# A Mamba layer's front on one core: GpSimd takes two blocks at a time, u of block 0 and the mean's matmul move back

## The chip, the cores and the metric

The kernel runs on one core of a Trainium2 chip. The metric is the device time of one execution in microseconds (us); lower is better. Five engines work side by side, each through its own list of instructions: TensorE (PE in the profile; its weight loads are PEld), VectorE (DVE), ScalarE (ACT), GpSimd (POOL) and SyncE (SP), which here issues the DMA transfers. They wait for each other by semaphores that are written out by hand.

## The reference

Two layers on an image tensor of 2 x 512 x 64 x 64; the change touches only the first half of the first one. Cut to what matters:

```python
xf = gn(x).reshape(B, C, -1).transpose(0, 2, 1)             # 2 x 4096 tokens x 512
xn = (xf - mu) * rsqrt(var + EPS) * ln_w + ln_b
xin, z = split(xn @ in_proj_w.T, 2, axis=-1)                # 1024 channels each
u = silu(conv1d(xin, conv_w) + conv_b)                      # 4 taps, per channel
dt, Bm, Cm = split(u @ x_proj_w.T)
delta = softplus(dt @ dt_proj_w.T + dt_proj_b)
y = selective_scan(u, delta, A, Bm, Cm, D_skip) * silu(z)   # uses delta * u
x = x + (y @ out_proj_w.T)                                  # end of layer 0
x = x + memory_layer(gn(x), m)                              # layer 1: softmax over 1024 slots
```

softplus is written as max(d, 0) + log(1 + exp(-|d|)), with a correction of the logarithm.

## The kernel before

The program runs in phases: a setup, the **front** (all of layer 0 up to delta, delta * u, u and z, which it spills to memory), the scan, and layer 1. The diff lies in the front, `front()`.

The front works on 16 **chunks** g of 512 tokens: 8 of the first image (first batch, b = 0), 8 of the second (b = 1). In each chunk the 1024 channels are 8 **blocks** m of 128; a block is a tile of 128 partitions x 512 columns. Every engine has a function `main(b, j, after, first)` that is its list for one chunk; `chunks()` runs it over the chunks. A list also does part of the work of the neighbouring chunks: the last part of chunk g - 1 (delta), and the layer norm of chunk g + 1.

- **TensorE** projects x and z of the 8 blocks (`project`, 12 matmuls each: values are split in a high and a low part), x_proj (`project_x`, which takes u block by block, L590), then delta's projection (`project_dt`, L582, "the dt matmuls"), in two halves of four blocks: the first after x of block 0 of the next chunk, the second after z of block 2. The layer norm's sums over partitions are matmuls too: `mean` (L535) and `var` (L539). Four PSUM banks `mm` take the projections in turn; a bank is free again when its readers are done (`bank_free`), so x of block 3 waits until the first dt block of the second half has been read.
- **ScalarE** copies x out of PSUM with its history (`keep_x`, L428 to L435), gives u (`silu_u`, L444) and z (`silu_z`, L450), takes |d| (`absolute`, L457), exp and log of four blocks at once (L462, L468), copies dt (`copy_dt`, L473) and squares for the variance (`square`, L412).
- **VectorE** takes the positive part of d (`positive`, L708), convolves a block (`conv`, L695 and L699), rounds exp(-|d|) against 1 for the correction (`rounded`, L714), and does the layer norm of chunk g + 1: the group norm's scale and shift of the four k tiles (L654, here called the normalisations), an add of halves to 1024 and then to 512 columns (`add_blocks`, L646 and L648; once for the values, once for the squares), centring (L668), the reciprocal of sd (L672), the product with it (L676), and the split of xn in high casts and low differences (L683, L686). In the first batch it also takes statistics of the second (L740).
- **GpSimd** finishes delta and du of chunk g - 1, four instructions a block: the log less the rounded value, plus the exact one, plus the positive part (delta), times u (du). Its blocks 0 to 3 can start when the first half's log and rounding are done (`s_ln`, `s_r`), blocks 4 to 7 when the second half's are.
- **SyncE** loads x and spills z, u, delta and du.

The tile `du` also holds the log, and `u` of block m is overwritten by `silu_u` of the next chunk; so `silu_u(g, m)` waits for GpSimd's product of that block (`s_du`). `conv(g, m)` for m = 2 and up waits for u of block m - 2 (two accumulators). So GpSimd's progress holds ScalarE's u, and u holds x_proj, the copy of dt, and the next chunk's dt matmuls, exp and log. Nothing else sets the order: it is that of the lists.

Of the kernel before, what the change touches and what calls it, by code (L numbers as in the profile page):

```python
# [24 lines left out]
ALU = mybir.AluOpType  # L25
# [12 lines left out]
KD = DI // P  # L38
# [174 lines left out]
def front(nc, keep, d):  # L213
# [16 lines left out]
    with ExitStack() as ctx:  # L230
# [7 lines left out]
        u = w.sb("u", [P, KD, T])  # L238
        z = w.sb("z", [P, 4, T])
        delta = w.sb("delta", [P, KD, T])  # L240
# [142 lines left out]
        @block.gpsimd  # L383
        def _(pool):
            def main(b, j, after, first):
                if after(1) is None:
                    return
                g = b * NJ + j
                for m in range(KD):
                    n = KD * g + m  # L390
                    pool.wait_ge(s_r, 2 * g + m // 4 + 1)
                    pool.wait_ge(s_ln, 2 * g + m // 4 + 1)
                    nc.gpsimd.tensor_tensor(du[:, m, :], du[:, m, :], r[:, m % 4, :], ALU.subtract).then_inc(s_c1, 1)  # L393
                    pool.wait_ge(s_c1, n + 5)
                    nc.gpsimd.tensor_tensor(du[:, m, :], du[:, m, :], e[:, m, :], ALU.add).then_inc(s_c2, 1)
                    pool.wait_ge(s_rl, n + 1 + KD)
                    pool.wait_ge(s_c2, n + 1 + KD)
                    nc.gpsimd.tensor_tensor(delta[:, m, :], delta[:, m, :], du[:, m, :], ALU.add).then_inc(s_dl, 1)
                    pool.wait_ge(s_dl, n + 1)
                    nc.gpsimd.tensor_tensor(du[:, m, :], u[:, m, :], delta[:, m, :], ALU.mult).then_inc(s_du, 1)  # L400

            pool.sem_inc(s_c1, 4)
            pool.sem_inc(s_c2, KD)
            pool.sem_inc(s_du, KD)
            chunks(pool, main)

        @block.scalar
        def _(act):
# [29 lines left out]
            def silu_u(g, m):  # L438
                n = KD * g + m
                act.wait_ge(s_cv, n + 5)  # L440
                act.wait_ge(s_du, n + 1)
                if m % 4 == 0:
                    act.wait_ge(st_u[m // 4], 16 * g + 16)
                nc.scalar.activation(u[:, m, :], acc[:, m % 2, :], ACT.Silu).then_inc(s_u, 1)  # L444
# [30 lines left out]
            def main(b, j, after, first):  # L475
                g = b * NJ + j
                ends = after(1) is None or after(1)[0] != b
                if not first:
                    copy_dt(g - 1)
                keep_x(g, 0, ends)  # L480
                if not first:
                    for m in range(4):
                        absolute(g - 1, m)
                    exp(g - 1, 0)
                    log(g - 1, 0)
                silu_z(g, 0)
                keep_x(g, 1, ends)
                silu_z(g, 1)
                if after(1) and ends:
                    group_root()  # L490
                keep_x(g, 2, ends)
                silu_u(g, 0)
                silu_z(g, 2)
                if not first:
                    for m in range(4, KD):
                        absolute(g - 1, m)
                if b == 0 and not first:
                    act.wait_ge(s_bn, KC * (g + 1))
                if after(1):
                    square(g + 1)  # L500
                if not first:
                    exp(g - 1, 1)
                    log(g - 1, 1)
                silu_u(g, 1)
                for m in range(3, KD):
                    keep_x(g, m, ends)
                    silu_z(g, m)
                    silu_u(g, m - 1)
                    if m == 4 and after(1):
                        root(g + 1)  # L510
                silu_u(g, KD - 1)
# [19 lines left out]
        def _(pe):  # L531
# [61 lines left out]
            def main(b, j, after, first):  # L593
                g = b * NJ + j
                if not first:
                    project_x(g - 1)
                project(g, "x", 0, first)
                if not first:
                    pe.wait_ge(s_dt, g + 1)
                    project_dt(g - 1, 0, 4)  # L600
                project(g, "z", 0, first)
                project(g, "x", 1, first)
                if after(1) and after(1)[0] != b:
                    group_mean(g)
                project(g, "z", 1, first)
                if after(1) and after(1)[0] != b:
                    group_var()
                project(g, "x", 2, first)
                if after(1):
                    mean(g + 1)  # L610
                project(g, "z", 2, first)
                if not first:
                    project_dt(g - 1, 4, KD)
                for m in range(3, KD):
                    project(g, "x", m, first)
                    project(g, "z", m, first)
                    if m == 4 and after(1):
                        var(g + 1)
# [1371 lines left out]
```

## Time and profile before

| | |
|---|---|
| three runs | 4823.06, 4826.04, 4826.55 us; median 4826.04 |
| the profiled execution | 4830.83 us, span 4829.1 |
| busy in the span | PE 94%, DVE 85%, ACT 61%, POOL 70% |
| the front's beat | about 65 us a chunk |
| GpSimd in the front | L393, L395, L398, L400, 120 instructions each |
| GpSimd idle ahead of L393 | 373.3 us, for ScalarE's log (L468) |

A row of a timeline gives the start in us from the start of the span, the duration of the whole row in us (several instructions of one kind in a row are merged, with their count at the end), the engine, the line, the operation, what it writes and reads, and in brackets the idle time just before with what ended it. The duration of an instruction holds the time that it is blocked after it has been issued. A row of TensorE counts each matmul of 32-bit values as two passes.

### The profile page before, as it was taken

The numbers are of one execution on the slowest core, as the hardware profiler recorded it, in microseconds if no ns is written. First come the engines' busy times: TensorE is split into PE (matmuls) and PEld (weight loads), VectorE is DVE, ScalarE is ACT, GpSimd is POOL, SyncE is SP. The second block draws the span as 40 slices with busy tenths as digits, with TensorE's granted clock in tenths as the row PEclk, the third lists the DMA queues.
The fourth block names the chain that finished last, engine by engine and source line by source line (L and its number), as shares of the span: only waits on it lengthen the run. The fifth ranks groups of instructions, "written<-read, shape, count | busy, mean of one in ns | idle before, by whom it ended". The sixth has DMA issues, their size and how long they took to land. (4 is left out here: it accounts for less than half of the span.)

```text
span 4829.1 us, 120025 instructions
## 1 busy us (share of the span) xinstructions
PE 4546.0 (94%) x47164; PEld 2990.0 (62%) x47164; DVE 4099.6 (85%) x4361; ACT 2968.9 (61%) x6018; POOL 3365.3 (70%) x1679
## 2 busy tenths in 40 slices
PE   6999899995899999999999999999999899999999
PEld 5666666663555555555555555555555688888787
DVE  6888888877999999999999999999998677777332
ACT  2666666665777777777777777677765445553211
POOL 0666677664999999999999999999997222222000
PEclk9999999997999999999999999999999999999999
DMA  4344434335233323332333323332332111111453
GB/s 170 135 154 175 162 131 145 137 135 176 77 99 98 98 79 100 98 99 78 100 98 98 98 83 102 93 98 88 100 99 78 55 70 79 79 78 79 196 204 139
DMA packets 195579, 538.39 MB, mean 111 GB/s; under 512 B 15904, under 2 KB 15920, under 8 KB 186016
## 3 DMA queue, kind: packets, MB, share of 16 engines
q1 hardware_dynamic: 190144, 482.41, 30.2%
q0 software_dynamic: 4960, 49.25, 2.6%
q8 instruction: 346, 5.67, 0.5%
q14 instruction: 129, 1.06, 0.1%
HBM read 329.22 MB, written 202.38 MB: 110 GB/s over the span
## 5 line engine op out<-in xcount | busy, mean ns | idle before, releaser
L1047 POOL TENSOR_TENSOR sc_hc<-sc_hc,sc_c_rep 128x1024 f32<-128x1024 f32 x1024 | 2389.1, 2376 | 144.7 <-ACT sc_state L1060 115.7
L1242 DVE TENSOR_TENSOR_SCAN sc_hc<-l_m,sc_state,sc_ring 128x512 f32<-128x512 f32 x2048 | 2424.3, 1273 | 30.1 <-PE sc_ring L1169 24.4
L1092 ACT ACTIVATE l_m<-l1s_v,l_neg_a 128x512 f32<-128x512 f32 x2048 | 1351.4, 707 | 5.8 <-DMA l1s_v<-spill 5.4
L1169 PEld LDWEIGHTS sc_ring<-sc_diag,l1s_iota 64*64 64x64 f32 x32768 | 900.2, 133 | 474.6 <-issue 472.7
L1169 PE MATMUL sc_ring<-sc_diag,l1s_iota 64*64 64x128 f32 x32768 | 1045.9, 274 | 58.5 <-DVE sc_hc L1242 44.5
L1179 PE MATMUL sc_y_ps<-sc_hc,sc_fold 128*64 128x512 f32 x4096 | 937.4, 600 | 0.0
L1060 ACT ACTIVATE sc_state<-sc_hc 128x2 f32<-128x2 f32 x1024 | 207.0, 202 | 632.3 <-DVE sc_hc L1242 631.2
L1179 PEld LDWEIGHTS sc_y_ps<-sc_hc,sc_fold 128*64 128x64 f32 x4096 | 271.9, 137 | 485.2 <-issue 466.8
L1512 POOL TENSOR_TENSOR l_count<-l_count,as_oh 128x1024 f32<-128x1024 f32 x64 | 182.5, 2851 | 507.7 <-DVE as_oh L1706 507.7
L923 PE MATMUL sc_o_ps<-l_et,l_sums 128*128 128x512 f32 x960 | 469.0, 611 | 5.2 <-ACT sc_b_col L1070 5.2
L71 PE MATMUL fr_mm<-fr_xn_hi,l0f_w_in_hi 128*128 128x512 f32 x1024 | 437.0, 427 | 26.7 <-DVE fr_delta L708 11.8
L393 POOL TENSOR_TENSOR fr_du<-fr_du,fr_r 128x512 f32<-128x512 f32 x120 | 168.6, 1405 | 373.3 <-ACT fr_du L468 373.3
L72 PE MATMUL fr_mm<-fr_xn_hi,l0f_w_in_lo 128*128 128x512 f32 x1024 | 411.9, 402 | 0.0
L73 PE MATMUL fr_mm<-fr_xn_lo,l0f_w_in_hi 128*128 128x512 f32 x1024 | 411.3, 402 | 0.0
L699 DVE SCALAR_TENSOR_TENSOR fr_acc<-fr_xr,l0f_conv_w,fr_acc 128x512 f32<-128x512 f32 x384 | 290.3, 756 | 13.7
L1076 ACT ACTIVATE sc_diag<-sc_fold,sc_b_col 128x64 f32<-128x64 f32 x960 | 299.8, 333 | 0.0
L71 PEld LDWEIGHTS fr_mm<-fr_xn_hi,l0f_w_in_hi 128*128 128x128 f32 x1024 | 198.4, 194 | 112.3 <-ACT fr_e L457 41.7
L923 PEld LDWEIGHTS sc_o_ps<-l_et,l_sums 128*128 128x128 f32 x960 | 166.0, 193 | 141.4 <-issue 134.8
L72 PEld LDWEIGHTS fr_mm<-fr_xn_hi,l0f_w_in_lo 128*128 128x128 f32 x1024 | 197.5, 193 | 57.6 <-issue 13.1
L73 PEld LDWEIGHTS fr_mm<-fr_xn_lo,l0f_w_in_hi 128*128 128x128 f32 x1024 | 196.8, 192 | 48.0
L71 PE MATMUL as_sc_ps<-l1s_mt_hi,as_v_hi 128*128 128x512 f32 x512 | 207.6, 405 | 2.8 <-issue 2.3
L1831 ACT ACTIVATE ro_e_hi<-l_et 128x4096 fp32r<-128x4096 f32 x15 | 54.5, 3632 | 250.4 <-PE ro_o_ps L73 246.9
(194 smaller groups left out, 6437.3 us busy)
## 6 DMA issues: line engine op xcount, KB each, us to landing
sc_duz<-spill SPq DMA_DIRECT2D x128, 768.0 KB, 5.9
l1s_v<-spill SPq DMA_DIRECT2D x256, 256.0 KB, 4.0
spill<-fr_z SPq DMA_DIRECT2D x64, 512.0 KB, 2.8
spill<-fr_u SPq DMA_DIRECT2D x32, 1024.0 KB, 9.9
spill<-fr_du SPq DMA_DIRECT2D x32, 1024.0 KB, 4.3
spill<-fr_delta SPq DMA_DIRECT2D x32, 1024.0 KB, 6.5
sc_c_rep<-bc SPq DMA_DIRECT2D x128, 256.0 KB, 4.3
soft<-l_et SPq DMA_DIRECT2D x16, 2048.0 KB, 6.2
```

Of the source, the lines that this page charges most:

```text
L71: nc.tensor.matmul(out, lhs[0], rhs[0], start=start, stop=False)
L72: nc.tensor.matmul(out, lhs[1], rhs[0], start=False, stop=False)
L73: return nc.tensor.matmul(out, lhs[0], rhs[1], start=False, stop=stop)
L699: last = nc.vector.scalar_tensor_tensor(acc[:, m % 2, :], xr[:, slot, i:i + T], keep.conv_w[:, m, i:i + 1], acc[:, m % 2, :], ALU.mult, AL ...
L923: done = nc.tensor.matmul(o_ps[:], w_out[:, i, m * P:(m + 1) * P], yg[:, u, i, :], start=(i == 0), stop=(i == KD - 1))
L1047: nc.gpsimd.tensor_tensor(hc[:, p], hc[:, p], c_rep[:, 2 * q:2 * q + 2, :], ALU.mult).then_inc(s_hp, 1)
L1060: nc.scalar.activation(state[:, i, 2 * p:2 * p + 2], hc[:, p, :, T - 1], ACT.Copy).then_inc(s_st, 1)
L1076: nc.scalar.activation(diag[:, u, n, k, :], fold[:], ACT.Copy, scale=b_col[:, k, n:n + 1]).then_inc(s_diag, 1)
L1092: nc.scalar.activation(da[:, p % 4, r, :], delta[:, i % 2, p % 2, :], ACT.Exp, scale=keep.neg_a[:, c:c + 1]).then_inc(s_da, 1)
L1169: done = nc.tensor.matmul(to[:, :, k::4], dut[rows, i % 2, k, HALF * h:HALF * h + HALF], diag[rows, u, 4 * q + c:4 * q + 4:2, k, :], start ...
L1179: done = nc.tensor.matmul(y_ps[HALF * h:HALF * h + HALF, :], fold[:], hc[:, 2 * q + h, r, :], start=False, stop=(q == 3 and r == 1), skip_ ...
L1242: nc.vector.tensor_tensor_scan(hc[:, p, r, :], da[:, p % 4, r, :], ring[:, SLOT[at], r::2], state[:, i, 2 * p + r:2 * p + r + 1], ALU.mult ...
```

## The change

GpSimd's loop goes over blocks in steps of two; each of its four instructions takes two neighbouring blocks, 1024 columns, and raises its semaphore by 2. The waits are those of the second block of the pair. ScalarE's u of block 0 moves from ahead of z of block 2 to behind the absolute values of the second half. TensorE's matmul for the mean of the next chunk moves from ahead of z of block 2 to behind it.

```diff
-                for m in range(KD):
-                    n = KD * g + m
+                for m in range(0, KD, 2):
+                    n = KD * g + m + 2
+                    two = slice(m, m + 2)
                     pool.wait_ge(s_r, 2 * g + m // 4 + 1)
                     pool.wait_ge(s_ln, 2 * g + m // 4 + 1)
-                    nc.gpsimd.tensor_tensor(du[:, m, :], du[:, m, :], r[:, m % 4, :], ALU.subtract).then_inc(s_c1, 1)
-                    pool.wait_ge(s_c1, n + 5)
-                    nc.gpsimd.tensor_tensor(du[:, m, :], du[:, m, :], e[:, m, :], ALU.add).then_inc(s_c2, 1)
-                    pool.wait_ge(s_rl, n + 1 + KD)
-                    pool.wait_ge(s_c2, n + 1 + KD)
-                    nc.gpsimd.tensor_tensor(delta[:, m, :], delta[:, m, :], du[:, m, :], ALU.add).then_inc(s_dl, 1)
-                    pool.wait_ge(s_dl, n + 1)
-                    nc.gpsimd.tensor_tensor(du[:, m, :], u[:, m, :], delta[:, m, :], ALU.mult).then_inc(s_du, 1)
+                    nc.gpsimd.tensor_tensor(du[:, two, :], du[:, two, :], r[:, m % 4:m % 4 + 2, :], ALU.subtract).then_inc(s_c1, 2)
+                    pool.wait_ge(s_c1, n + 4)
+                    nc.gpsimd.tensor_tensor(du[:, two, :], du[:, two, :], e[:, two, :], ALU.add).then_inc(s_c2, 2)
+                    pool.wait_ge(s_rl, n + KD)
+                    pool.wait_ge(s_c2, n + KD)
+                    nc.gpsimd.tensor_tensor(delta[:, two, :], delta[:, two, :], du[:, two, :], ALU.add).then_inc(s_dl, 2)
+                    pool.wait_ge(s_dl, n)
+                    nc.gpsimd.tensor_tensor(du[:, two, :], u[:, two, :], delta[:, two, :], ALU.mult).then_inc(s_du, 2)
...
                 keep_x(g, 2, ends)
-                silu_u(g, 0)
                 silu_z(g, 2)
                 if not first:
                     for m in range(4, KD):
                         absolute(g - 1, m)
+                silu_u(g, 0)
...
                 project(g, "x", 2, first)
+                project(g, "z", 2, first)
                 if after(1):
                     mean(g + 1)
-                project(g, "z", 2, first)
                 if not first:
                     project_dt(g - 1, 4, KD)
```

GpSimd's list in the front, from the start of a chunk (fr_du, fr_r, fr_e, fr_delta, fr_u are the tiles du, r, e, delta and u). Before:

```order
L393 TENSOR_TENSOR fr_du<-fr_du,fr_r 128x512
L395 TENSOR_TENSOR fr_du<-fr_du,fr_e 128x512
L398 TENSOR_TENSOR fr_delta<-fr_delta,fr_du 128x512
L400 TENSOR_TENSOR fr_du<-fr_u,fr_delta 128x512
L393 TENSOR_TENSOR fr_du<-fr_du,fr_r 128x512
```

Now (the lines of the file have moved by one):

```order
L394 TENSOR_TENSOR fr_du<-fr_du,fr_r 128x1024
L396 TENSOR_TENSOR fr_du<-fr_du,fr_e 128x1024
L399 TENSOR_TENSOR fr_delta<-fr_delta,fr_du 128x1024
L401 TENSOR_TENSOR fr_du<-fr_u,fr_delta 128x1024
L394 TENSOR_TENSOR fr_du<-fr_du,fr_r 128x1024
```

Nothing moved on GpSimd; each row stands for two blocks, and there are half as many.

ScalarE's list around u of block 0 (fr_u), z of block 2 (fr_z), the first absolute value of the second half (fr_e<-fr_mm), the squares (fr_sq) and exp's table. Before:

```order
L444 ACTIVATE fr_u<-fr_acc 128x512
L447 REGISTER_ALU
L450 ACTIVATE fr_z<-fr_mm,l0f_b_in 128x512
L455 REGISTER_ALU
L456 REGISTER_ALU
L457 ACTIVATE fr_e<-fr_mm 128x512
...
L412 ACTIVATE fr_sq<-l0f_v 128x2048
L461 REGISTER_ALU
L462 ACT_TABLE_LOAD
```

Now:

```order
L451 ACTIVATE fr_z<-fr_mm,l0f_b_in 128x512
L456 REGISTER_ALU
L457 REGISTER_ALU
L458 ACTIVATE fr_e<-fr_mm 128x512
...
L445 ACTIVATE fr_u<-fr_acc 128x512
L499 ISA
L411 REGISTER_ALU
L413 ACTIVATE fr_sq<-l0f_v 128x2048
L462 REGISTER_ALU
L463 ACT_TABLE_LOAD
```

u of block 0 now stands between the absolute values and the squares; no table load has come or gone.

TensorE's list between x of block 2 and the dt matmuls of the second half (fr_st_ps is the mean's bank). Before, z of block 2 stands between the two:

```order
L73 MATMUL fr_mm<-fr_xn_lo,l0f_w_in_hi 128x512
L533 ISA
L534 REGISTER_ALU
L535 MATMUL fr_st_ps<-fr_half,l0f_mean_w 128x512
L562 REGISTER_ALU
L71 MATMUL fr_mm<-fr_xn_hi,l0f_w_in_hi 128x512
...
L560 REGISTER_ALU
L582 MATMUL fr_mm<-fr_dt,l0f_w_dt 128x512
```

Now:

```order
L73 MATMUL fr_mm<-fr_xn_lo,l0f_w_in_hi 128x512
L563 REGISTER_ALU
L71 MATMUL fr_mm<-fr_xn_hi,l0f_w_in_hi 128x512
...
L534 ISA
L535 REGISTER_ALU
L536 MATMUL fr_st_ps<-fr_half,l0f_mean_w 128x512
L561 REGISTER_ALU
L583 MATMUL fr_mm<-fr_dt,l0f_w_dt 128x512
```

The mean's matmul now stands right ahead of the dt matmuls, behind the 12 matmuls of z of block 2. VectorE's and SyncE's lists are as before.

## Rows read from the trace of the kernel before

**Rows 1.** Timeline of ScalarE, the copy of dt; columns as told above.
```profile
129.59 0.69 ACT L473 ACTIVATE fr_dt<-fr_xd_ps,fr_ones 128x512 f32<-128x512 f32 x1 [1.31 <-PE fr_xd_ps L590]
...
520.57 0.69 ACT L473 ACTIVATE fr_dt<-fr_xd_ps,fr_ones 128x512 f32<-128x512 f32 x1 [1.93 <-PE fr_xd_ps L590]
592.95 0.69 ACT L473 ACTIVATE fr_dt<-fr_xd_ps,fr_ones 128x512 f32<-128x512 f32 x1 [2.72 <-PE fr_xd_ps L590]
...
1053.85 0.69 ACT L473 ACTIVATE fr_dt<-fr_xd_ps,fr_ones 128x512 f32<-128x512 f32 x1 [2.16 <-PE fr_xd_ps L590]
```

**Rows 2.** Timeline of GpSimd, one chunk of the second batch.
```profile
869.10 1.67 POOL L393 TENSOR_TENSOR fr_du<-fr_du,fr_r 128x512 f32<-128x512 f32 x1 [16.06 <-ACT fr_du L468]
870.84 2.15 POOL L395 TENSOR_TENSOR fr_du<-fr_du,fr_e 128x512 f32<-128x512 f32 x1
...
917.25 1.32 POOL L400 TENSOR_TENSOR fr_du<-fr_u,fr_delta 128x512 f32<-128x512 f32 x1
935.88 1.66 POOL L393 TENSOR_TENSOR fr_du<-fr_du,fr_r 128x512 f32<-128x512 f32 x1 [17.31 <-ACT fr_du L468]
```

**Rows 3.** GpSimd's lines L393 and L1047: duration in ns, min/median/max.
```profile
L393 POOL TENSOR_TENSOR fr_du<-fr_du,fr_r x120: 1272/1297/2277, 142.7 to 1105.7; 128x512 f32<-128x512 f32 x120
L1047 POOL TENSOR_TENSOR sc_hc<-sc_hc,sc_c_rep x1024: 2337/2374/2437, 1163.5 to 3711.7; 128x1024 f32<-128x1024 f32 x171
```

**Rows 4.** Timeline of VectorE, the same chunk as rows 2.
```profile
869.73 2.12 DVE L646 TENSOR_TENSOR fr_half<-l0f_v 128x1024 f32<-128x1024 f32 x1
871.88 1.66 DVE L648 TENSOR_TENSOR fr_half<-fr_half 128x512 f32<-128x512 f32 x1
...
874.31 2.34 DVE L699 SCALAR_TENSOR_TENSOR fr_acc<-fr_xr,l0f_conv_w,fr_acc 128x512 f32<-128x512 f32 x3
876.55 2.28 DVE L668 TENSOR_TENSOR l0f_v<-l0f_v,fr_st_ps 128x2048 f32<-128x2048 f32 x1
879.39 2.49 DVE L708 TENSOR_SCALAR fr_delta<-fr_mm 128x512 f32<-128x512 f32 x4 [0.55 <-ACT fr_e L457]
...
891.70 0.81 DVE L695 TENSOR_SCALAR fr_acc<-fr_xr,l0f_conv_w,l0f_conv_b 128x512 f32<-128x512 f32 x1 [1.00 <-ACT fr_xr L429]
...
897.89 3.35 DVE L672 RECIPROCAL fr_rs<-fr_sd 128x512 f32<-128x512 f32 x1
...
904.15 2.28 DVE L676 TENSOR_TENSOR l0f_v<-l0f_v,fr_rs 128x2048 f32<-128x2048 f32 x1
...
912.53 4.92 DVE L683 CAST fr_xn_hi<-l0f_v 128x512 fp32r<-128x512 f32 x4
```

**Rows 5.** Timeline of ScalarE, the squares of the same chunk.
```profile
880.68 1.94 ACT L412 ACTIVATE fr_sq<-l0f_v 128x2048 f32<-128x2048 f32 x1
```

**Rows 6.** Timeline of TensorE at the end of the same chunk.
```profile
919.32 2.08 PE L590 MATMUL fr_xd_ps<-fr_u,l0f_w_xp 128*128 128x512 f32 x2 [4.00 <-ACT fr_u L444]
...
925.89 2.35 PE L582 MATMUL fr_mm<-fr_dt,l0f_w_dt 33*128 33x512 f32 x8
```

**Rows 7.** Timelines of VectorE, ScalarE and TensorE, end of a first-batch chunk.
```profile
316.74 2.47 DVE L740 BATCH_NORM_STATS2 keep_stats<-fr_sq 128x512 f32 x4
...
322.20 2.07 DVE L683 CAST fr_xn_hi<-l0f_v 128x512 fp32r<-128x512 f32 x4
324.19 2.49 DVE L686 TENSOR_TENSOR fr_xn_lo<-l0f_v,fr_xn_hi 128x512 fp32r<-128x512 f32 x4
...
323.07 0.60 ACT L444 ACTIVATE fr_u<-fr_acc 128x512 f32<-128x512 f32 x1 [4.73 <-POOL fr_du L400]
...
329.26 2.35 PE L582 MATMUL fr_mm<-fr_dt,l0f_w_dt 33*128 33x512 f32 x8
```

**Rows 8.** Timelines of VectorE and TensorE in chunk 7.
```profile
539.21 4.75 DVE L654 TENSOR_SCALAR l0f_v<-l0f_v,keep_scale,keep_shift 128x512 f32<-128x512 f32 x4
...
547.88 2.08 PE L535 MATMUL fr_st_ps<-fr_half,l0f_mean_w 128*128 128x512 f32 x2 [9.18 <-DVE fr_half L648]
```

**Rows 9.** 920 to 923 us: busy time by engine, TensorE's granted clock, DMA.
```profile
920.00:923.00 3.00, 3.00 (x7) 1.77 (x6) 0.93 (x2) 0.69 (x1) 0.00 (x0) 0.50 1.02 369
```

## The prediction, made before the changed kernel ran

> **What bounds the kernel now.** I read the page first: its slices show that GpSimd works in two stages, the front (to about 1150 us) and the scan, and the diff touches the front alone. Then I read ScalarE's timeline for the copy of dt, which comes once a chunk and so beats the front's time [rows 1]: chunks 1 to 6 (first batch) take (520.57 - 129.59) / 6 = 65.2 us each, chunk 7, where the batch changes, 72.4, chunks 8 to 14 (second batch) (1053.85 - 592.95) / 7 = 65.8 each. Fifteen chunks hold GpSimd work, so 1 us in each is 0.3% of the kernel.
>
> Next GpSimd's timeline in one chunk of the second batch [rows 2]. It starts its 32 instructions at 869.10 (call this S), ends the last at 918.57 (S + 49.5), then sits idle for 17.3 us until ScalarE's logarithm for the next chunk. That idle time is a loop through all engines: the last product releases u of block 7, TensorE has waited 4.00 us for that [rows 6], runs the next chunk's x block 0, then starts the dt matmuls at 925.89 = S + 56.8; from there absolute values, exp and log reach GpSimd at 935.88, 10.0 later. So period = (S to dt matmuls) + 10.0, and in this stretch GpSimd is what ends last. VectorE stands just behind: its timeline is full from 891.70 until it ends the split of xn [rows 4].
>
> Third, the two engines disturb each other. VectorE's add of two halves at 869.73 takes 2.12, while GpSimd's first instruction ends at 870.76: the add really works 871.85 - 870.76 = 1.1. GpSimd's second instruction starts at 870.84, takes 2.15 instead of 1.3 and ends at 872.99; the add of 512 columns begun at 871.88 ends 0.55 after that [rows 2, 4]. So they take turns, a whole instruction at a time. The Trainium skill says the same of the port pair that both use: an exclusive lock, held for the whole instruction, the loser fully blocked (SBUF — State Buffer, section "SBUF: two separate sides"). It speaks against this change, since a longer GpSimd instruction is a longer block; by it the sum is the one below, and with the port merely shared it would be the second rival (GpSimd alone). The turns above agree with it.
>
> **The change, part by part.** *Pairs on GpSimd.* Per chunk 32 instructions of 512 columns become 16 of 1024. The trace has that shape: the scan's product takes 2.34 at least, 2.37 in the median, against 1.27 and 1.30 for 512 columns [rows 3]. With about 0.08 between instructions that is 32 x 1.36 = 43.5 against 16 x 2.43 = 38.9, so 4.6 less work a chunk. Against it stands VectorE's longer block: 2.35 per turn instead of 1.3. I walk the chunk of [rows 2, 4] anew from S, all in us after S.
> - The last of VectorE's four normalisations holds GpSimd until 0.4 (its first instruction took 1.66, not 1.27). Pair instruction 1 runs 0.4 to 2.75. The add of 1024 follows, to 3.85; instruction 2 to 6.15; the add of 512 to 6.75 (before 4.4); instruction 3 to 9.05, instruction 4 to 11.45. Blocks 0 and 1 of du are free at 11.45; before, block 0 was free two instructions after 873.54, near 7.0.
> - VectorE: convolution of block 1 to 9.85 (3.1 each), centring to 12.1 (before 9.7), the positive parts of blocks 4 to 7 to 14.5, convolution 2 to 17.6 (before 15.8).
> - Squares: their adds start at 17.6 and meet the third instruction of the second pair (16.4 to 18.75): first add to 19.85, GpSimd's fourth to 22.15, second add to 22.75, rounding to 23.9 (before 21.6). GpSimd, done with two pairs at 22.15, waits for the rounding and starts the third at 24.0: 1.8 of its 4.6 are gone here.
> - Convolutions 3 and 4, the reciprocal (3.3) and convolution 5 take VectorE to 36.45. The product with 1/sd meets pair 4's second instruction (36.15 to 38.5) and runs 38.5 to 40.75. Convolutions 6 and 7 end at 47.0, GpSimd at 45.45.
> - The split of xn (before 4.92 for its casts, disturbed [rows 4]) now finds GpSimd done: 2.0 + 2.4 [rows 7], to 51.5. u of block 7 waits for convolution 7 alone and is ready at 47.7. TensorE was ready for it at 919.32 - 4.00, S + 46.2 [rows 6]; with the 1.9 that x of block 3 loses (below) that is 48.1, so it no longer waits. Then 0.7 for u's matmul and 2.7 for x block 0 (half of the 5.4 below) give 51.5; but the last three of its matmuls need the end of the split and some 0.8, so dt starts at 52.3. Period 62.3: against the mean of 65.8 this is -3.5. VectorE is now what ends last.
>
> The turns can fall otherwise. If the product with 1/sd gets its turn first (as it did at 904.15, 2.28 long), VectorE is 2.2 earlier and TensorE decides, dt at 51.7: -4.1. If one more turn is lost, 2.35: -1.2.
>
> In the first batch VectorE also does four statistics of the next batch, 2.47 [rows 7], ahead of convolution 7, which then ends at 49.4, the split at 53.8, dt at 54.6: period 64.6 against 65.2. But TensorE waits 1.4 for u of block 7 there, and a wait before x block 0 has cost more than itself: behind the 4.00 in [rows 6] the granted clock is 0.50, the lower of its two levels (1.2 instead of 2.4 GHz) [rows 9], and x block 0 takes until 925.89, some 5.4. In the first batch, from u of block 7 to the dt matmuls went 329.26 - 323.07 = 6.2 [rows 7]; if that stays, dt comes at 49.5 + 6.2 = 55.7, period 65.7. Between the two, 64.6 and 65.7, I take no change.
>
> Chunk 7: the four normalisations come late, while GpSimd runs, and took 4.75 [rows 8], one turn of 1.2 each. With turns of 2.45 they take 9.8, and each of the two adds some 1.2 more: the sum is ready 7.4 later. Before, z of block 2 stood between the mean's matmul and the dt matmuls, some 4 us at the clock behind such a wait (x block 0 took 5.4); now it runs inside the wait. 7.4 - 4 = some 3 us later come the squares, exp, log and GpSimd's second half: +3. Chunk 15 has no normalisation to collide with: GpSimd's 4.6 less, of which I take under half, as TensorE's own projections stand close behind: -2 (0 to -4.6).
>
> *u of block 0 behind the absolute values.* Pairs free block 0 only at 11.45 instead of 7.0; in its old place ScalarE would have held z of block 2, the absolute values and so exp behind it. Now it costs its own 0.6, hidden behind the centring that the squares wait for (12.1, before 11.6). From the squares to x of block 3 the chain takes 11.0 (880.68 to 891.70, [rows 4, 5]), so convolution 3 could start at 23.1: below the 23.9 above. Convolution 2, which needs u of block 0, starts at 14.5. Cost nothing; without that cover at most 0.6 a chunk.
>
> *The mean's matmul behind z of block 2.* The sum is ready at 6.75. TensorE is there by 4.4, when the sum came before, and z of block 2 takes 2.7: 7.1, so the wait that pairs would cause is covered, 2.4 a chunk. Chunk 7, where the matmul waited 9.18 [rows 8], is reckoned above. What is late next is x of block 3: its bank needs the positive part of block 4, now 1.9 later (12.7 for 10.8), so TensorE pauses some 2 us there. By the walk 0.8 of that can still be hidden in the second batch (51.5 against 52.3).
>
> **Sum.** 7 x (-3.5) + 6 x 0 + 3 - 2 = -23.5 us. The profiled execution took 4830.83 (span 4829.1), 4.8 above the median of the runs; the difference goes on that median: 4826.0 - 23.5 = 4802.5.
>
> **The rivals.**
> - *The product with 1/sd goes first* in most chunks: 7 x (-4.1), 6 x (-2) where it saves 2.2 of VectorE's time, + 1 - 2 = -42, so 4784. For it: at 904.15 it did. Against: by the walk it arrives 0.3 us after GpSimd's instruction has begun.
> - *GpSimd alone counts*: all of 4.6 reaches the end, 15 times, -69, so 4757. For it: GpSimd ends last now. Against: the turns, and a VectorE with hardly a gap left.
> - *TensorE's clock*: the 2 us pause ahead of x of block 3 brings the lower clock, as the wait in [rows 6, 9] did. A stretch like that one loses 2.7; 0.8 are hidden in the second batch, and 1.7 in the first, where VectorE ends its split 2.4 later: 7 x 1.9 + 6 x 1 = 19 of the gain go back, 4822, no change that can be told.
> - *VectorE's split collides (slower).* If GpSimd's last pair ends after the split begins, each cast waits a turn of 2.45, as the normalisations in chunk 7 waited one each [rows 8]. It decides once GpSimd ends 1.55 us later than I work out in the second batch, 4 in the first. With two casts caught the second batch gets -3.5 + 4.9 = +1.4 a chunk, with one the first +1.9: 7 x 1.4 + 6 x 1.9 + 3 = +24, so 4850. For it: the casts are caught now, 4.92 for 2.07. Against: GpSimd ends 4 us earlier.
>
> That the pairs do not come about is excluded by the order of GpSimd's instructions.
>
> **How the numbers follow.** Forecast 0.45 (own range 4790 to 4816), product first 0.17, GpSimd alone 0.06, clock 0.17, collision 0.15. A measurement of this kernel tells about 0.2% (10 us) from no change. Faster by more: 0.40 of the forecast, the first and the second rival, together 0.63; within 0.2%: the other 0.05 and nearly all of the clock's case, 0.21; slower: 0.16. The range 4778 to 4836 leaves out the case of GpSimd alone and the outer half of the collision, some 0.15.
>
> **What would show it.** GpSimd's front instructions at 2.35 undisturbed, and a wait for the rounding ahead of its third pair; VectorE's two adds near 3 us each where they were 2.1 and 1.7; the second batch's beat near 62.3, the first's near 65, chunk 7 near 75; in the second batch TensorE's wait for u of block 7 near nothing. I am wrong if the beat of the two batches moves alike, if the casts still take 4.9 or more, or if GpSimd still ends last.

## The result, and the profile after

The changed kernel takes **4807.18 us** (median of 6 runs, 4804.95 to 4811.48) against 4827.81 us for the kernel before on the same chip (6 runs, 4823.06 to 4832.04): a ratio of **0.9958, 95% interval 0.9948 to 0.9968**, or 20.6 us less. The forecast was 23.5 us less and 4802.5 us. The profiled span is 4803.0 us, 26.1 less than before.

The front's beat is again read from ScalarE's copy of dt, which answers to [rows 1] (all lines have moved down by one). Timeline of ScalarE after:

```profile
128.30 0.69 ACT L474 ACTIVATE fr_dt<-fr_xd_ps,fr_ones 128x512 f32<-128x512 f32 x1 [1.31 <-PE fr_xd_ps L591]
...
508.54 0.69 ACT L474 ACTIVATE fr_dt<-fr_xd_ps,fr_ones 128x512 f32<-128x512 f32 x1 [1.25 <-PE fr_xd_ps L591]
587.49 0.69 ACT L474 ACTIVATE fr_dt<-fr_xd_ps,fr_ones 128x512 f32<-128x512 f32 x1 [4.78 <-PE fr_xd_ps L591]
...
1029.21 0.69 ACT L474 ACTIVATE fr_dt<-fr_xd_ps,fr_ones 128x512 f32<-128x512 f32 x1 [2.92 <-PE fr_xd_ps L591]
```

| stretch | before | after | change | forecast |
|---|---|---|---|---|
| chunks 1 to 6, mean beat | 65.16 | 63.37 | 6 x -1.8 = -10.7 | 0 |
| chunk 7 | 72.38 | 78.95 | +6.6 | +3 |
| chunks 8 to 14, mean beat | 65.84 | 63.10 | 7 x -2.7 = -19.2 | -24.5 |
| ahead of the first copy, and chunk 15 | | | -1.3 and -1.7 | -2 |

The sum is -26.3 in the profiled pair. The total came out close, but by other shares.

**A chunk of the second batch.** GpSimd's timeline, which answers to [rows 2], with S = 852.95:

```profile
852.95 2.75 POOL L394 TENSOR_TENSOR fr_du<-fr_du,fr_r 128x1024 f32<-128x1024 f32 x1 [17.81 <-ACT fr_du L469]
855.85 3.20 POOL L396 TENSOR_TENSOR fr_du<-fr_du,fr_e 128x1024 f32<-128x1024 f32 x1
...
876.93 2.39 POOL L394 TENSOR_TENSOR fr_du<-fr_du,fr_r 128x1024 f32<-128x1024 f32 x1 [1.82 <-DVE fr_r L715]
...
886.94 2.41 POOL L394 TENSOR_TENSOR fr_du<-fr_du,fr_r 128x1024 f32<-128x1024 f32 x1
889.49 4.27 POOL L396 TENSOR_TENSOR fr_du<-fr_du,fr_e 128x1024 f32<-128x1024 f32 x1
...
896.47 2.35 POOL L401 TENSOR_TENSOR fr_du<-fr_u,fr_delta 128x1024 f32<-128x1024 f32 x1
915.62 2.75 POOL L394 TENSOR_TENSOR fr_du<-fr_du,fr_r 128x1024 f32<-128x1024 f32 x1 [16.80 <-ACT fr_du L469]
```

It ends at 898.82, S + 45.9 (before S + 49.5). The next chunk starts 62.67 later. VectorE in the same chunk, which answers to [rows 4]:

```profile
853.57 3.22 DVE L647 TENSOR_TENSOR fr_half<-l0f_v 128x1024 f32<-128x1024 f32 x1
856.82 2.77 DVE L649 TENSOR_TENSOR fr_half<-fr_half 128x512 f32<-128x512 f32 x1
...
889.16 2.33 DVE L677 TENSOR_TENSOR l0f_v<-l0f_v,fr_rs 128x2048 f32<-128x2048 f32 x1
...
897.60 2.51 DVE L684 CAST fr_xn_hi<-l0f_v 128x512 fp32r<-128x512 f32 x4
900.03 2.48 DVE L687 TENSOR_TENSOR fr_xn_lo<-l0f_v,fr_xn_hi 128x512 fp32r<-128x512 f32 x4
```

The product with 1/sd (L677) begins 0.33 us before GpSimd's next instruction and gets its turn first; that instruction then takes 4.27 us instead of 2.40. VectorE so ends its split at 902.51, S + 49.6. TensorE in the same chunk, which answers to [rows 6]:

```profile
865.63 0.77 PE L71 MATMUL fr_mm<-fr_xn_hi,l0f_w_in_hi 128*128 128x512 f32 x1 [2.87 <-DVE fr_delta L709]
...
895.85 7.03 PE L591 MATMUL fr_xd_ps<-fr_u,l0f_w_xp 128*128 128x512 f32 x16
...
905.60 2.35 PE L583 MATMUL fr_mm<-fr_dt,l0f_w_dt 33*128 33x512 f32 x8
```

The 4.00 us that it waited for u of block 7 in [rows 6] are gone: L591 runs its matmuls in one piece. In their stead it waits 2.87 us at S + 12.7, ahead of x of block 3, for VectorE's positive part of block 4. Before, in the chunk of [rows 6], it waited 0.72 there:

```profile
880.23 0.47 PE L71 MATMUL fr_mm<-fr_xn_hi,l0f_w_in_hi 128*128 128x512 f32 x1 [0.72 <-DVE fr_delta L708]
```

Two windows behind the new pause, and one ahead of the dt matmuls that answers to [rows 9] (busy time of PE, PEld, DVE, ACT and POOL, then the granted clock, DMA share and GB/s):

```profile
863.00:866.00 3.00, 0.37 (x1) 0.40 (x2) 3.00 (x3) 2.58 (x5) 3.00 (x2) 0.84 0.00 0
866.00:870.00 4.00, 4.00 (x13) 3.13 (x13) 3.89 (x7) 3.97 (x3) 3.69 (x3) 0.69 0.00 0
903.00:906.00 3.00, 3.00 (x14) 2.13 (x14) 0.00 (x0) 0.84 (x3) 0.00 (x0) 1.00 1.03 384
```

The lower clock level now follows this pause (0.84 and 0.69), and the granted clock is full in the last window, where it was 0.50 in [rows 9]. From S + 12.7 on TensorE waits for nobody before its dt matmuls at S + 52.65, and its L591 runs to 902.88, past the end of VectorE's split. So TensorE ends last. The view of waits between 200 and 1100 us (us in all, times, longest) shows the same trade, before and after:

```profile
ACT fr_u L444 <- POOL fr_du L400: 142.2, 47, 5.0
...
PE fr_mm L71 <- DVE fr_delta L708: 11.1, 16, 0.7
```

```profile
ACT fr_u L445 <- POOL fr_du L401: 42.1, 38, 3.5
...
PE fr_mm L71 <- DVE fr_delta L709: 36.4, 16, 2.9
```

**Chunk 7**, the answer to [rows 8], VectorE and TensorE (S = 521.55; before, S = 533.99):

```profile
526.74 10.04 DVE L655 TENSOR_SCALAR l0f_v<-l0f_v,keep_scale,keep_shift 128x512 f32<-128x512 f32 x4
...
542.89 2.08 PE L536 MATMUL fr_st_ps<-fr_half,l0f_mean_w 128*128 128x512 f32 x2 [13.82 <-DVE fr_half L649]
544.89 3.79 PE L583 MATMUL fr_mm<-fr_dt,l0f_w_dt 33*128 33x512 f32 x8
```

The four normalisations take 10.04 us instead of 4.75, which is one long turn each, and the mean's matmul waits 13.82 instead of 9.18. The Trainium skill has a VectorE operation that needs the port pair shared with GpSimd fully blocked while a GpSimd instruction holds that pair, for the whole instruction (SBUF — State Buffer, section "SBUF: two separate sides"); by that rule the price grows with the length of the instruction, and these rows agree.

The dt matmuls behind the mean take 3.79 us. Before, with z of block 2 ahead of them, they took 1.99:

```profile
554.18 1.99 PE L582 MATMUL fr_mm<-fr_dt,l0f_w_dt 33*128 33x512 f32 x8
```

### The profile page after: what moved, and what is told of

The parts are those of the page before. It is cut to its first block and busy times, and to the rows that moved or that the text cites. A ratio compares the mean times of both kernels' runs of the same rounds, so it can differ in the third digit from the quotient of the medians.

```text
span 4803.0 us, 119681 instructions
## 1 busy us (share of the span) xinstructions
PE 4543.3 (95%) x47164; PEld 2996.6 (62%) x47164; DVE 4115.2 (86%) x4361; ACT 2969.6 (62%) x6018; POOL 3299.3 (69%) x1439
## 5 line engine op out<-in xcount | busy, mean ns | idle before, releaser
L394 POOL TENSOR_TENSOR fr_du<-fr_du,fr_r 128x1024 f32<-128x1024 f32 x60 | 148.4, 2474 | 419.0 <-ACT fr_du L469 395.4
L71 PEld LDWEIGHTS fr_mm<-fr_xn_hi,l0f_w_in_hi 128*128 128x128 f32 x1024 | 200.7, 196 | 133.5 <-issue 51.7
L1832 ACT ACTIVATE ro_e_hi<-l_et 128x4096 fp32r<-128x4096 f32 x15 | 54.5, 3632 | 250.6 <-PE ro_o_ps L73 247.2
```

The source lines that it names most:

```text
L71: nc.tensor.matmul(out, lhs[0], rhs[0], start=start, stop=False)
```

## The experiments

The beats in the table are worked out as in [rows 1] from each run's own timeline of ScalarE. Ratios are against runs of the kernel before in the same job (4827.26 us for the first four, 4829.06 for the next four, 4828.84 for the next three and 4829.43 for the last).

| run | time, us | ratio (95% interval) | chunks 1 to 6 | chunk 7 | chunks 8 to 14 |
|---|---|---|---|---|---|
| pairs, without the moves | 4823.47 | 0.9991 (0.9981 to 1.0) | 64.78 | 78.34 | 63.65 |
| mean's matmul back | 4816.27 | 0.9977 (0.9968 to 0.9987) | 65.12 | 79.40 | 62.89 |
| moves, without pairs | 4816.02 | 0.9978 (0.9968 to 0.9987) | 64.07 | 70.01 | 64.94 |
| short statistics | 4806.49 | 0.9956 (0.9939 to 0.9973) | 63.29 | 77.84 | 63.31 |
| positive part of block 4 first | 4788.33 | 0.9913 (0.9897 to 0.993) | 62.88 | 77.34 | 61.39 |
| single blocks, a chunk too late | 4812.12 | 0.9967 (0.9951 to 0.9984) | 63.11 | 77.86 | 63.97 |
| the last two together | 4792.95 | 0.9922 (0.9906 to 0.9939) | 62.88 | 78.50 | 61.87 |
| pairs for blocks 4 to 7 alone | 4800.62 | 0.9939 (0.992 to 0.9958) | 63.44 | 69.64 | 63.82 |
| chunk 7 on single blocks | 4799.42 | 0.9943 (0.9929 to 0.9956) | 63.21 | 70.69 | 63.53 |
| positive part first, chunk 7 single | 4789.36 | 0.9917 (0.9903 to 0.9932) | 62.26 | 70.24 | 62.71 |
| moves and positive part first, no pairs | 4822.14 | 0.9987 (0.9978 to 0.9996) | 64.76 | 69.81 | 64.85 |
| load of x ahead of the store of u | 4781.23 | 0.9905 (0.9888 to 0.9921) | 62.24 | 70.22 | 61.38 |

**Pairs without the moves.** Both moves of the change undone, in ScalarE's and TensorE's lists:

```diff
                 keep_x(g, 2, ends)
+                silu_u(g, 0)
                 silu_z(g, 2)
...
-                silu_u(g, 0)
...
-                project(g, "z", 2, first)
                 if after(1):
                     mean(g + 1)
+                project(g, "z", 2, first)
```

> Pairs on GpSimd alone, with u of block 0 and the mean's matmul at their old places. Both theories take the pairs' walk as it stands; they differ in what ends last after it. By 'VectorE ends last': ScalarE waits for the first pair at S + 11.4 with z of block 2 and the absolute values behind it, squares come 2.9 later than with the moves, x of block 3 and with it convolution 3 some 2 later: beat 64.6 to 65 in both batches' chunks. By 'TensorE ends last' TensorE starts x of block 3 some 1.5 later (14.2 instead of 12.7 after S): beat 64.2 to 65. Chunk 7 loses the 4 us of z of block 2 as well: near 83. Total near the kernel before or some us above, 4825 to 4840. Rival 'the pairs alone made the gain, the moves are nothing': 4805 to 4810.

It can't be told from no change. The second batch gains 2.2 us a chunk (65.84 to 63.65), the first 0.4, and chunk 7 gives 6 back. The rival with the pairs alone is out. Neither theory had the second batch's beat (64.6 or 64.2 at least), the time (4825 to 4840) or chunk 7 (near 83) quite right.

**Mean's matmul back.** The last two changed lines of the diff above alone; u of block 0 stays moved.

> The change with only the mean's matmul put back ahead of z of block 2. In the common chunks TensorE waits 2.4 for the sum there, and so no longer ahead of x of block 3, which the positive part holds until 12.7 after S anyway: by 'TensorE ends last' the beat stays at 62.7 to 63.7 (or falls by 1, if the shorter pause spares the lower clock); by 'VectorE ends last' the squares come 2 later and convolution 3 some 1.2, beat + 1.2 in 13 chunks. Chunk 7 loses z of block 2's 4 us, which the wait of 14 us for the sum now hides: near 83. So 4811 by the first theory, 4826 by the second.

The place of the mean's matmul is worth 1.75 us a chunk in the first batch (65.12 against 63.37), nothing in the second (62.89 against 63.10) and 0.45 in chunk 7. So 'VectorE ends last' was right for the first batch and 'TensorE ends last' for the second; the time lies between the two, and chunk 7 (79.40) lost far less than the 4 us that both took for z of block 2. Why the first batch: with TensorE's wait for the sum ahead of z of block 2, x of block 3 comes later, and VectorE waits 1.4 to 2.6 us for it ahead of convolution 3. In four of the six chunks the product with 1/sd, which in the changed kernel wins its turn, also loses it. VectorE and ScalarE of this run, in one of these four (S = 338.91):

```profile
376.62 3.43 DVE L677 TENSOR_TENSOR l0f_v<-l0f_v,fr_rs 128x2048 f32<-128x2048 f32 x1
...
388.65 0.60 ACT L445 ACTIVATE fr_u<-fr_acc 128x512 f32<-128x512 f32 x1 [3.15 <-DVE fr_acc L700]
```

The product begins at S + 37.7 instead of 36.2 and takes 1.1 us longer, TensorE has no long pause ahead of x of block 3 (0.72 here), and u of block 7 comes late from VectorE: ScalarE waits 3.15 us for it (0.55 in a chunk after), and here VectorE does end last. In the second batch VectorE is as late (its casts begin at S + 47.2 for 44.6), but it has no statistics there, and TensorE still ends behind it.

**Moves without pairs.** GpSimd's loop as in the kernel before, with both moves:

```diff
-                for m in range(0, KD, 2):
-                    n = KD * g + m + 2
-                    two = slice(m, m + 2)
+                for m in range(KD):
+                    n = KD * g + m
```

> The kernel before with both moves and without the pairs. GpSimd keeps ending last in both theories, so the common chunks keep their beat of 65.2 and 65.8 (at most 0.6 more, u of block 0 ahead of the squares). Chunk 7 wins the 4 us of z of block 2, which runs inside the wait for the sum: 72.4 becomes near 68.5. Total 4822 to 4830. Rival 'the moves alone carry the gain': 4807.

The moves by themselves gain 11 us. Only chunk 7 was expected to win (72.38 became 70.01), but both batches' beats fall too (65.16 to 64.07, 65.84 to 64.94). Two neighbouring second-batch chunks of the trace show how; TensorE, S = 659.7 and S = 724.2:

```profile
672.85 0.77 PE L71 MATMUL fr_mm<-fr_xn_hi,l0f_w_in_hi 128*128 128x512 f32 x1 [2.87 <-DVE fr_delta L708]
714.19 2.35 PE L582 MATMUL fr_mm<-fr_dt,l0f_w_dt 33*128 33x512 f32 x8
...
735.15 0.47 PE L71 MATMUL fr_mm<-fr_xn_hi,l0f_w_in_hi 128*128 128x512 f32 x1 [1.16 <-DVE fr_delta L708]
774.28 2.07 PE L590 MATMUL fr_xd_ps<-fr_u,l0f_w_xp 128*128 128x512 f32 x2 [4.04 <-ACT fr_u L444]
779.75 2.35 PE L582 MATMUL fr_mm<-fr_dt,l0f_w_dt 33*128 33x512 f32 x8
```

In the first, TensorE pauses 2.87 us ahead of x of block 3, runs slower behind it, and then is late enough to wait for u of block 7 no more: dt at S + 54.5. In the second the pause there is 1.16 us, it waits 4.04 for u of block 7, and x of block 0 behind that wait runs at the lower level: dt at S + 55.6. The granted clock is 0.55 and 0.88 behind the 4.04 (774 to 777 and 777 to 780 us), and 1.00 in the same place of the first chunk (709 to 715). So TensorE's pause has two places, and the one in the middle of the chunk costs less here: it falls into time that TensorE would have waited for u of block 7, and the chain to dt runs through x of block 0. That fits the moves' gain in the two batches; the two pauses differ in length, so it is a reading of these rows and no test.

**Short statistics.** The four statistics of the first batch over 32 of 512 columns, 0.47 us instead of 2.46; most of the next batch's statistics is left out.

```diff
-                    nc.vector.bn_stats(keep.stats[:, KC + k, j, :], sq[:, k, :]).then_inc(s_bn, 1)
+                    nc.vector.bn_stats(keep.stats[:, KC + k, j, :], sq[:, k, 0:32]).then_inc(s_bn, 1)
```

> The change with the statistics of the second batch taken from 32 of 512 columns, which leaves out most of that work: VectorE's four instructions ahead of convolution 7 in the first batch go from 2.46 to under 0.7 us. By 'VectorE ends last' the first batch's beat falls by 1.8 to 2 a chunk, -11 to -12 in all: 4795. By 'TensorE ends last' it stays at 62.7 to 64 and the total at 4805 to 4809.

Two us less on VectorE in each first-batch chunk change the beat by 0.1. So VectorE isn't what ends last in the first batch of the changed kernel either.

**Positive part of block 4 first.** On VectorE, ahead of the centring, so that TensorE's bank for x of block 3 is free sooner:

```diff
                 conv(g, 1)
+                if not first:
+                    positive(g - 1, 4)
                 if after(1):
                     centre(g + 1)
                 if not first:
-                    for m in range(4, KD):
+                    for m in range(5, KD):
                         positive(g - 1, m)
```

> The change, with VectorE's positive part of block 4 put ahead of centring instead of behind it, so that TensorE's bank for x of block 3 is free some 2.2 us earlier. By 'TensorE ends last' (its one pause in a chunk, 2.87 us ahead of x of block 3, and the lower clock behind it set the beat) the pause shrinks to under 1 us, and with it the stretch at the lower clock: the beat falls by 1 to 2.5 us a chunk until GpSimd's last pair and the split of xn end last again, total 4775 to 4794. By 'VectorE ends last' nothing is won, as VectorE does the same work and its squares come 0.6 later: 4805 to 4815.

TensorE in one second-batch chunk, S = 842.21:

```profile
852.75 0.47 PE L71 MATMUL fr_mm<-fr_xn_hi,l0f_w_in_hi 128*128 128x512 f32 x1 [0.72 <-DVE fr_delta L709]
...
888.91 1.98 PE L591 MATMUL fr_xd_ps<-fr_u,l0f_w_xp 128*128 128x512 f32 x4 [0.70 <-ACT fr_u L445]
893.63 2.35 PE L583 MATMUL fr_mm<-fr_dt,l0f_w_dt 33*128 33x512 f32 x8
```

The pause falls from 2.87 to 0.72 us, and the matmul behind it takes 0.47 instead of 0.77. The same window, of the changed kernel first and then of this run:

```profile
900.00:1020.00 120.00, 113.36 (x438) 81.72 (x437) 106.53 (x114) 81.79 (x122) 79.65 (x30) 0.96 0.43 154
```

```profile
900.00:1020.00 120.00, 114.49 (x446) 79.64 (x445) 110.64 (x119) 81.14 (x126) 84.58 (x32) 1.00 0.42 153
```

The granted clock is 1.00 where it was 0.96. The second batch's beat is 61.3 to 61.4 in every chunk, where it went 62.7, 63.7 by turns. dt comes at S + 51.4. So the pause and the clock behind it cost the changed kernel 1.7 us net a chunk of the second batch (0.5 in the first, where one chunk took 65.6 and the others 62.2 to 62.7). With them gone TensorE is early enough to wait 0.70 us again ahead of its last four matmuls of x_proj, which begin with u of block 6: GpSimd's last pair frees both last blocks at once.

**Single blocks, a chunk too late, and the two together.** Meant for chunk 7, where `after(1)` names the next batch:

```diff
+                ends = after(1)[0] != b
+                steps = [(m, 1) for m in range(KD)] if ends else [(m, 2) for m in range(0, KD, 2)]
+                for m, many in steps:
...
```

> The change, with GpSimd back to one block at a time in chunk 7 alone, where VectorE's four normalisations meet its instructions. If the two engines' turns make chunk 7 long (four turns of 2.5 instead of 1.2, and TensorE's long wait and lower clock behind it), its beat falls from 79 to the 70 that the moves alone gave, total 4797 to 4799. Rival: chunk 7 is long because of the moved u of block 0 or because of a first transfer of the new batch; then it stays near 79, total 4807.

> Both together: positive part of block 4 ahead of centring, and one block at a time in chunk 7. If the two causes are separate, the gains add: 8.9 below the run with the positive part alone, 4766 to 4786, and so 20 to 40 us below the change. By 'VectorE ends last' 4797 to 4806.

Both missed their aim. GpSimd's loop for chunk g works on delta of chunk g while the other engines are in chunk g + 1, so the single blocks fell in chunk 8, and chunk 7 kept 77.9 and 78.5 us. They say nothing on chunk 7.

**Pairs for blocks 4 to 7 alone**, in all chunks:

```diff
+                steps = [(m, 1) for m in range(4)] + [(m, 2) for m in range(4, KD, 2)]
+                for m, many in steps:
...
```

> The change with pairs only for blocks 4 to 7, and one block at a time for blocks 0 to 3, where VectorE's adds meet GpSimd. By the turns, VectorE's adds come 2.3 earlier than with pairs (as in the kernel before), so the positive part and x of block 3 are not late and TensorE's pause is gone; GpSimd wins only the second half, 2.2 us, ends near 47.4 after S, and now meets the casts of the split. Beat 62.5 to 63.5, chunk 7 near 69, total 4793 to 4800. If the length of the turns did not matter, GpSimd would lose 2.3 us a chunk against full pairs and the total would rise by up to 20.

Chunk 7 falls to 69.64 us: its length lay in the long instructions of its first half. The second batch's beat (63.82) and the time came out just above what was expected.

**Chunk 7 on single blocks**, with GpSimd's loop unrolled so that the work on chunk 6 has them:

```diff
+            main(0, NJ - 2, later(0, NJ - 2), 1)
+            main(0, NJ - 1, later(0, NJ - 1))
...
```

> The kernel after, with GpSimd's instructions on single blocks again in chunk 7 alone (the last chunk of the first batch, the one with the statistics of the whole batch); this is what the run with the single blocks one chunk too late meant to do. Theory, that chunk 7's extra length is turns lost by VectorE's group statistics and first half to the long GpSimd instructions: chunk 7 falls from 79 us to 70 to 72 us (it was 72.4 with single blocks before, 69.6 where only the first four blocks were single), nothing else moves, 4797 to 4800 us. Rival, that the length is TensorE's lower clock and the place of the mean's matmul there: chunk 7 stays at 76 us or more and the time within 4804 to 4810 us.

Chunk 7 takes 70.69 us, 8.3 less. The time is 29.4 us below its own runs of the kernel before, where the change is 20.6 below; the intervals of the two ratios overlap, so it is the beat that shows the gain. VectorE in chunk 7:

```profile
526.42 4.79 DVE L664 TENSOR_SCALAR l0f_v<-l0f_v,keep_scale,keep_shift 128x512 f32<-128x512 f32 x4
```

**Positive part first, chunk 7 single**: the two edits together.

> The positive part of block 4 ahead of the centring, and single blocks in chunk 7. Theory: the two gains lie in different chunks and add up: beats of 62.9 us and 61.4 us, chunk 7 at 70 to 71 us, so 4788.3 less 6 to 8 us, 4780 to 4783 us. Rival, that the shorter chunk 7 only hands its wait to the chunk behind it: chunk 8 grows by what chunk 7 gives, and the time stays at 4787 to 4790 us.

The rival came. Chunk 7 gives 7.1 us and chunk 8 takes 70.71 instead of 61.4. In chunk 8, VectorE and GpSimd:

```profile
585.62 8.18 DVE L664 TENSOR_SCALAR l0f_v<-l0f_v,keep_scale,keep_shift 128x512 f32<-128x512 f32 x4 [1.04 <-DMA l0f_v<-in_x]
...
585.92 2.51 POOL L394 TENSOR_TENSOR fr_du<-fr_du,fr_r 128x1024 f32<-128x1024 f32 x1 [15.86 <-ACT fr_du L478]
```

VectorE waited 1.04 us for the load of x. In other chunks it has its four normalisations nearly done when GpSimd starts; here GpSimd starts 0.3 us behind the first, so the other three take turns with the pairs, 8.18 us in all, and the mean's matmul waits 7.01.

**Moves and positive part first, no pairs.** The diff above on the kernel with the moves and single blocks.

> The kernel before with the two moves and with the positive part of block 4 ahead of the centring, GpSimd on single blocks throughout: the best version without the pairs. Theory, that without the pairs GpSimd itself ends last (48.5 us from its start, then 4.7 us to the copy of dt, at least 53.2 us against 51.4 us in the run with the pairs): the beat of the second batch stays at 64 to 65 us and the time at 4808 to 4816 us, so the pairs are what lets the earlier positive part pay. Rival, that all of the gain is TensorE's lost pause and the pairs add nothing to it: 4788 to 4798 us, beats near 62 us.

It is slower than the 4808 to 4816 expected: the earlier positive part, worth some 20 us with pairs (0.9913 against 0.9958), is worth nothing without them (0.9987 against 0.9978, with intervals that overlap). GpSimd ends at S + 49.1, so u of block 7 is late, TensorE has lost the pause in the middle and waits at the end, in nearly every chunk:

```profile
804.13 0.47 PE L71 MATMUL fr_mm<-fr_xn_hi,l0f_w_in_hi 128*128 128x512 f32 x1 [0.72 <-DVE fr_delta L708]
...
843.42 2.08 PE L590 MATMUL fr_xd_ps<-fr_u,l0f_w_xp 128*128 128x512 f32 x2 [2.96 <-ACT fr_u L444]
848.64 2.35 PE L582 MATMUL fr_mm<-fr_dt,l0f_w_dt 33*128 33x512 f32 x8
```

With S = 793.59, dt is back at S + 55.1. Pairs are what takes the wait at the end away; the positive part takes away the one in the middle, and that pays only then.

**Load of x ahead of the store of u**, on the run with both edits; SP's list:

```diff
                 if after(1):
                     load(*after(1), g + 1)
+                if not first:
+                    store_u(g - 1, 1)
...
-                store_u(g, 1)
```

> The run with the positive part first and chunk 7 on single blocks, and in all chunks the store of the second half of u behind the load of the next x instead of ahead of it. In that run chunk 8 took 70.7 us: VectorE waited 1.04 us for the loaded x, began its four scale instructions 0.3 us before GpSimd began its pairs instead of well ahead of them, and took 8.18 us for them (1.91 us in the run with chunk 7 alone on single blocks); the mean's matmul then waited 7.01 us. Theory, that this one late load is the whole of it: the load lands some 2 us sooner, the four take 2 to 2.5 us again, chunk 8 falls to 61.4 to 63 us, nothing else moves, 4780 to 4783 us. Rival, that the load is late for another reason than what is queued ahead of it: chunk 8 stays at 70 us, 4787 to 4791 us. Second rival, that the later store of u holds up ScalarE's next u in every chunk: beats above 62 us and the time above 4791 us.

The theory came. VectorE and GpSimd in chunk 8:

```profile
584.00 1.91 DVE L666 TENSOR_SCALAR l0f_v<-l0f_v,keep_scale,keep_shift 128x512 f32<-128x512 f32 x4
...
585.42 2.75 POOL L396 TENSOR_TENSOR fr_du<-fr_du,fr_r 128x1024 f32<-128x1024 f32 x1 [15.87 <-ACT fr_du L480]
```

The load is there in time, the four take 1.91 us, and all chunks from 8 on beat at 61.4. This version beats both kernels: 4781.23 us, 48 us less than its own runs of the kernel before.

## Why the prediction was right, and where it was not

- *The walk of one chunk to S + 36*: right. The pairs' first half, the adds of 3.22 and 2.77 us, blocks 0 and 1 of du free at S + 11.4, the centring's end at S + 11.9, the rounding's at 23.9 and the third pair at 24.0 with a wait of 1.82 came within 0.2 us.
- *GpSimd's own work, 4.6 less a chunk*: too much. The third pair's four instructions, which nothing disturbed, take 10.01 us (876.93 to 886.94), 2.50 each with the gap behind it instead of 2.43. Sixteen take 40.0 us, 3.5 less than the 43.5 before.
- *The product with 1/sd loses its turn*: wrong; it won by 0.33 us, the first rival. By the walk the item above decided it: GpSimd's instruction began at S + 36.54 and not at 36.15, the product at S + 36.21. The split ends at S + 49.6 for 51.5, and GpSimd at 45.9 for 45.45.
- *"VectorE is now what ends last"*: the main step that failed. TensorE ends last. The pause ahead of x of block 3 was sized right (some 2 us more; 0.72 became 2.87), but the sum hid 0.8 of it and left the clock behind it to the third rival. That rival came true beside the first. The first gave dt at S + 51.7; the rows show S + 52.65 and 53.64 by turns, so TensorE lost 1 to 2 us on it, where that rival had 1.9. Short statistics (no effect) and the positive part first (-1.7 us a chunk) show it. The two misses nearly cancel: -2.7 a chunk for the -3.5 forecast. In the sum too: the first rival's -42 and the 19 that the clock's rival gives back come to -23, next to the forecast's -23.5. So the total was met by two rivals that came true together, each with a chance of 0.17, and that is luck.
- *The first batch at no change*: wrong, -1.8 a chunk; the first rival had -2. The sum let TensorE's long way from u of block 7 to dt stay at 6.2 us, since it took a wait before x of block 0 for granted. That wait went in all six chunks, and with it the lower clock on x of block 0; VectorE, its product first in five of the six, has room for the statistics, as the short ones show. In the sixth the product loses its turn (4.52 us), and the beat is 64.10. In the run with the mean's matmul back VectorE is 2.6 to 3.1 us later at the casts, TensorE waits for u of block 7 (0.7 to 1.9 us) and the beat is 65.12: the first batch that the forecast had described.
- *Chunk 7 at +3*: +6.6. The sum ready 7.4 us later was right (7.5 in the rows, from S). The 4 us that z of block 2 inside the wait was to give back came, and were lost again to the clock, which this term left out. The dt matmuls start only 3.1 us later than before (S + 23.3 for 20.2), as the sum had it, but take 1.8 longer. GpSimd's second half still starts 2.6 us sooner than in the run with the matmul back (37.15 against 39.73 after S), but the chunk as a whole gains 0.45. Windows of the changed kernel and of that run, both from 20 us after S, show why:

```profile
541.55:545.55 4.00, 2.66 (x4) 1.01 (x6) 3.89 (x5) 0.00 (x0) 0.74 (x1) 0.50 0.00 0
545.55:549.55 4.00, 3.81 (x10) 1.30 (x7) 3.91 (x5) 1.92 (x4) 0.00 (x0) 0.50 0.00 0
549.55:553.55 4.00, 4.00 (x11) 3.17 (x10) 3.89 (x6) 3.97 (x5) 0.00 (x0) 0.50 0.02 4
553.55:557.55 4.00, 4.00 (x17) 3.17 (x17) 3.21 (x4) 3.97 (x3) 0.00 (x0) 0.89 0.00 0
```

```profile
553.06:557.06 4.00, 2.73 (x5) 1.50 (x6) 3.89 (x5) 0.00 (x0) 0.67 (x1) 0.50 0.00 0
557.06:561.06 4.00, 4.00 (x13) 2.85 (x13) 2.50 (x2) 0.31 (x1) 0.00 (x0) 0.68 0.00 0
561.06:565.06 4.00, 3.30 (x16) 1.94 (x13) 2.57 (x5) 3.63 (x7) 0.00 (x0) 1.00 0.00 0
```

  With z of block 2 behind the wait, the granted clock is full again in the third window; with the dt matmuls there, it is 0.50 in three. TensorE, which ends last, loses there what it won. The two kernels differ in that order alone, but with it the wait's length differs as well (13.82 us for 16.55); which of the two keeps the clock down was not tried.
- *u of block 0 behind the absolute values at no cost*: it holds on the whole, with a gain beside it. The runs "pairs, without the moves" and "mean's matmul back" differ in this move alone: 4823.47 against 4816.27 us, and no run of the one is as fast as any of the other. Of the 7 us, 4.5 lie in chunk 15 (61.88 to 57.35) and 2.8 in a single chunk of the second batch (66.81 to 63.99); the first batch's beat rose by 0.3 and chunk 7 by 1.1. With the mean's matmul at its new place the move was not run alone.
- *Both batches moving alike* was a sign set for being wrong: -1.8 and -2.7 are nearer to each other than 0 and -3.5.
- *The casts collide (slower)*: no. They take 1.9 to 2.5 us in the second batch (1.4 in the first, where GpSimd has ended); in the chunk shown GpSimd ends 1.2 us behind their start, and one of the four is caught.

## What to carry to other kernels

Where several engines stand within 2 us of each other at the end of a loop, work out for each when it would end if the others were free, and walk TensorE through its pauses too: here GpSimd was relieved, VectorE was expected to end last, and TensorE did. Behind TensorE's pauses of 2.87 us came a slower stretch, so look for a pause by its place as well as its length: one in the middle of the loop cost less here than one just ahead of the last chain, and removing it paid only with the other gone too (some 20 us with pairs, nothing without). Where two engines take turns, longer instructions on one cost most where several short operations of the other meet them one by one (chunk 7: 10.04 us for 4.75), and one late load can bring that about.

## What was not expected of the hardware

- A load 1.04 us late cost 9.3 us of a chunk (70.71 for 61.4): three of VectorE's four operations of 0.5 us fell behind GpSimd's start and waited a turn each (8.18 us for the four, for 1.91).
- TensorE's clock made a pattern of two chunks: behind the same pause of 2.87 us the lower level lasted differently by turns through the second batch, and the beats went 62.7 and 63.7. Every window's granted clock taken as a mix of 1 and 0.5, in the chunk shown above it lasted (1 - 0.84) / 0.5 x 3 + (1 - 0.69) / 0.5 x 4 = 3.4 us, in the chunk before it, by these windows, 6.8 (an estimate):

```profile
800.00:803.00 3.00, 1.04 (x3) 0.88 (x4) 3.00 (x5) 2.58 (x3) 2.99 (x2) 0.53 0.00 0
803.00:807.00 4.00, 4.00 (x11) 3.14 (x10) 3.89 (x7) 3.95 (x4) 3.70 (x2) 0.50 0.00 0
```

  Why it alternates was not settled.
